# An adapter layer moved into the attention layer ahead of it, with two heads to an output strip

### What does this kernel compute?

```python
x = x + L0_attention(layernorm(x), side, ctx)   # 16 heads of 8; 128 side keys and 120 context keys
x = x + L0_ffn(layernorm(x))                    # 8 experts, top 2, rows routed
x = x + L1_attention(layernorm(x), ctx)         # 16 heads of 8; 120 context keys
x = x + L1_ffn(layernorm(x))                    # the adapter:

def _L1_ffn_ref(x, Wg, bg, W1, W2):             # E = 8, R = 64
    ...
    logits = xf @ Wg.T + bg
    top_gates, top_idx = jax.lax.top_k(logits, K)          # K = 2
    top_gates = jax.nn.softmax(top_gates, axis=-1)
    h = jax.nn.gelu(jnp.einsum('nd,erd->enr', xf, W1), approximate=False)
    eout = SCALING * jnp.einsum('enr,edr->ned', h, W2)
    sel = jnp.take_along_axis(eout, top_idx[:, :, None], axis=1)
    out = jnp.sum(top_gates[:, :, None] * sel, axis=1)
```

### What was edited?

The adapter becomes a set of jobs and VectorE stages within the second attention layer: statistics one group behind, logits and inner layer two behind, gates and second product three behind. Its input stays in `out_t` (four buffers in place of two), and the result is added there and stored from there. The inner layer is computed with its features on partitions, so it isn't transposed afterwards; in return the gates are split into three bf16 parts, transposed and spread over the features by a matrix product. In both layers two heads share a strip of `ps_o`: the weights are (values, ones, zeros) or (zeros, values, ones) of 18 columns, and two products add up in one strip, so OB and the copy before it run twice a group in place of four times. In the second layer the copies XT and AT move from VectorE to ScalarE, and two more steps and a store end it.

```diff
+HIDDEN_UNIT = 5
+HEAD_COLS = DH + 1
+PAIRS = H // 2
...
-    LAST_STEP = NG + 1 if first else NG
+    LAST_STEP = NG + 1 if first else NG + 3
...
     if first:
         jobs = [
-            (0, 2, "MT", 2), (1, 0, "KP", 0), (1, 2, "OB", 3), (2, 0, "XT", 0), (2, 1, "AT", 0), (2, 2, "QP", 0),
-            (3, 0, "OP", 0), (4, 1, "VP", 0), (3, 2, "OB", 0), (5, 0, "MT", 0), (5, 1, "OB", 1), (7, 1, "OB", 2),
+            (0, 2, "MT", 2), (1, 0, "KP", 0), (1, 2, "OB", 1), (2, 0, "XT", 0), (2, 1, "AT", 0), (2, 2, "QP", 0),
+            (3, 0, "OP", 0), (4, 1, "VP", 0), (5, 0, "MT", 0), (5, 1, "OB", 0),
             (4, 0, "RC", 0), (6, 1, "RX", 0), (7, 0, "RQ", 0),]
     else:
         jobs = [
-            (0, 0, "QP", 0), (0, 1, "MT", 2), (1, 0, "KP", 0), (2, 0, "OB", 3), (3, 0, "AT", 0), (5, 0, "OP", 0),
-            (3, 1, "OB", 0), (5, 1, "MT", 0), (6, 1, "VP", 0), (6, 0, "OB", 1), (7, 0, "XT", 0), (7, 1, "OB", 2),]
+            (0, 0, "QP", 0), (0, 1, "FX", 0), (0, 2, "MT", 2), (1, 0, "KP", 0), (1, 1, "OB", 1), (1, 2, "FT", 0),
+            (2, 0, "AT", 0), (2, 1, "FL", 0), (2, 2, "FG", 0), (3, 0, "OP", 0), (3, 1, "FG", 1), (3, 2, "FG", 2),
+            (4, 0, "FG", 3), (5, 0, "FY", 0), (5, 1, "MT", 0), (5, 2, "FY", 2), (6, 0, "OB", 0), (6, 1, "VP", 0),
+            (7, 0, "XT", 0),]
...
-        UNIT = [
-            ("job", 0), ("scores", 0), ("max", 0), ("scores", 1), ("values", 0), ("values", 1), ("job", 1),
-            ("max", 1),]
+        UNITS = [[
+            ("job", 0), ("scores", 0), ("max", 0), ("scores", 1), ("values", 0), ("job", 1), ("values", 1),
+            ("max", 1), ("job", 2),]] * 8
+        UNITS[HIDDEN_UNIT] = [
+            ("hidden", 0), ("hidden", 1), ("values", 0), ("hidden", 2), ("values", 1), ("job", 0), ("hidden", 3),
+            ("max", 0), ("job", 1), ("scores", 0), ("max", 1), ("scores", 1), ("job", 2),]
...
-        ON_ACT = ("QP", "KP", "MT", "RX", "RQ", "RC") + (("XT", "AT") if first else ())
-        ON_DVE = ("VP", "OB", "OP") + (() if first else ("XT", "AT"))
+        ON_ACT = ("QP", "KP", "MT", "XT", "AT", "RX", "RQ", "RC", "FX", "FT")
+        ON_DVE = ("VP", "OB", "OP", "FL", "FG", "FY")
...
+                if not first and (g + -4).exists:
+                    store(g + -4)
...
+            def hidden(f, i):
+                n = hid_no(f, i)
+                act.wait_ge(sc_filled, n + 1)
+                if i == 0:
+                    emptied(act, f + -1, "FG", 3)
+                nc.scalar.activation(ad.hT[:, i], ps_sc[n % NSC][:], ACT.Gelu).then_inc(sc_read, 1)
...
-                    if u % 2 == 0 and gp.exists:
+                    if u % 4 == 0 and gp.exists:
                         act.wait_ge(pv_done, gp.n * UPS + up + 1)
 
-                        wait(act, recip_ready, gp.n * GB + up // 2)
+                        wait(act, misc_filled, job_done(gp + (up // 4 - 1), "OB", 1 - up // 4))
                         nc.scalar.copy(o_sb[:], ps_o[:]).then_inc(o_read, 1)
...
                     for j in range(quarter * 4, quarter * 4 + 4):
-                        h = hf * HALF + j
-                        r, col = 32 * (h % 4), (h // 4) * S
-                        last = mm(ps_o[r:r + DH + 1, col:col + S], v_t[t][p][:, b, h, :],
-                                  p_t[t][u % 2][:, j * S:(j + 1) * S], start=(t == 0), stop=(t == NT - 1))
+                        r, col, pair = 32 * (j % 4), (b % 2 * 2 + hf) * S, b * PAIRS + hf * 4 + j % 4
+                        last = mm(ps_o[r:r + 2 * HEAD_COLS, col:col + S],
+                                  v_t[t][p][:, pair, quarter:quarter + 2].rearrange("k c e -> k (c e)"),
+                                  p_t[t][u % 2][:, j * S:(j + 1) * S],
+                                  start=(quarter == 0 and t == 0), stop=(quarter == 1 and t == NT - 1))
...
+    def take_vector(self, dve, f, name, b, misc):
...
+        if name == "FG":
+            if b == 0:
+                wait(dve, self.misc_filled, self.job_done(f + -1, "FY", 2))
+            return v.tensor_tensor(self.gated[:, b], self.hT[:, b], misc[:], ALU.mult)
+        x3 = self.out_t[f.n % len(self.out_t)][:, b:b + 2].rearrange("s b d -> s (b d)")
+        return v.scalar_tensor_tensor(x3, misc[:, 0:2 * D], SCALING, x3, ALU.mult, ALU.add)
+
+    def hidden(self, i, bank):
+        return self.nc.tensor.matmul(bank[:], self.w1T[:, i * 128:(i + 1) * 128], self.xnT[:], start=True, stop=True)
...
+    def fill(self, pe, f, name, b, misc, ident, ident_bf):
+        mm, transpose = self.nc.tensor.matmul, self.nc.tensor.transpose
+        if name == "FX":
+            pe.wait_ge(self.normed, f.n + 1)
+            for j in range(GB):
+                last = transpose(misc[:, j * S:(j + 1) * S], self.xn[:, j], ident[:])
+        elif name == "FL":
...
+            for j in range(GB):
+                last = mm(misc[:, j * E:(j + 1) * E], self.xnT[:, j * S:(j + 1) * S], self.wgT[:], start=True, stop=True)
+        elif name == "FT":
+            pe.wait_ge(self.parts_ready, f.n + 1)
+            for j in range(GB):
+                last = transpose(misc[0:GATE_ROWS, j * S // 2:(j + 1) * S // 2].bitcast(BF16), self.parts[:, j], ident_bf[:])
+        elif name == "FG":
...
+            picks = self.pick_expert[:].rearrange("p e r -> p (e r)")[:, b * 128:(b + 1) * 128]
+            last = mm(misc[:], picks, self.gT[:], start=True, stop=True)
+        else:
...
+            for j in range(2):
+                for k in range(EC):
+                    last = mm(misc[:, j * D:(j + 1) * D], self.gated[:, k, (b + j) * S:(b + j + 1) * S], self.w2T[:, k],
+                              start=(k == 0), stop=(k == EC - 1))
...
+ADAPTER_STAGES = {
+    (2, 1): [(2, Adapter.pick, 0)], (3, 0): [(2, Adapter.pick, 1)], (3, 1): [(1, Adapter.statistics, 0), (2, Adapter.pick, 2)],
+    (4, 0): [(1, Adapter.statistics, 1), (2, Adapter.pick, 3)], (4, 1): [(1, Adapter.statistics, 2)],
+    (5, 0): [(2, Adapter.weigh, 0)], (5, 1): [(2, Adapter.weigh, 1)], (6, 0): [(2, Adapter.weigh, 2)],
+    (6, 1): [(2, Adapter.split_gates, 0)], (7, 0): [(1, Adapter.normalise, 0), (1, Adapter.normalise, 1)],
+    (7, 1): [(2, Adapter.split_gates, 1)], (0, 0): [(3, Adapter.split_gates, 2)], (0, 1): [(3, Adapter.split_gates, 3)],
+}
...
-        attention_layer(nc, x1, x3, None, None, a["ctx_t"], 1, consts[1], route, stacks, ys)
-    adapter_layer(nc, x3, out, a["wg_t"], a["bg"], a["W1_t"], a["W2_t"])
+        attention_layer(nc, x1, out, None, None, a["ctx_t"], 1, consts[1], route, stacks, ys,
+                        adapter_w=(a["wg_t"], a["bg"], a["W1_t"], a["W2_t"]))
```

More of the change, by code:

```diff
@@ L82, in run_steps, with attention_layer @@
         step(Group(n // 2, n % 2))
-def attention_layer(nc, x_in, x_out, side_t_in, ctx_in, ctx_t_in, layer, consts, route, stacks, ys=None, expert_w=None):
+def attention_layer(nc, x_in, x_out, side_t_in, ctx_in, ctx_t_in, layer, consts, route, stacks, ys=None, expert_w=None,
+                    adapter_w=None):
     first = layer == 0
-    LAST_STEP = NG + 1 if first else NG
+    LAST_STEP = NG + 1 if first else NG + 3
     KEYS = [S, SC] if first else [SC]
@@ L141, in job_group @@
             return 1
-        if name == "RC":
+        if name in ("RC", "FX", "FL"):
             return -2
+        if name in ("FT", "FG", "FY"):
+            return -3
         if name in ("AT", "OP", "RX", "RQ"):
@@ L179, in attention_layer @@
         stats = sb("stats", [S, GB, 6])
-        mv = sb("mv", [S, GB, 2])
-        rstd = sb("rstd", [S, GB])
+        mv_all = sb("mv", [S, GB if first else 2 * GB, 2])
+        rstd_all = sb("rstd", [S, GB if first else 2 * GB])
+        mv, rstd = mv_all[:, 0:GB], rstd_all[:, 0:GB]
         xn = sb("xn", [S, GB, D])
@@ L191, in attention_layer @@
         q_st, k_st = two(lambda p: stacks.of_queries(p)), two(lambda p: stacks.of_keys(p, NK))
-        v_t = [two(lambda p: sb(f"v{t}_{p}", [KEYS[t], GB, H, DH + 1])) for t in range(NT)]
+        v_t = [two(lambda p: sb(f"v{t}_{p}", [KEYS[t], GB * PAIRS, 3, HEAD_COLS])) for t in range(NT)]
         p_t = [two(lambda p: sb(f"p{t}_{p}", [KEYS[t], HALF * S])) for t in range(NT)]
@@ L197, in attention_layer @@
         o_sb = sb("o_sb", [D, 4 * S])
-        rden = sb("rden", [S, H])
+        rden = sb("rden", [S, 2 * PAIRS, 2])
         att = sb("att", [S, GB, H, DH])
         attT = sb("attT", [D, GB * S])
-        out_t = two(lambda p: sb(f"out{p}", [S, GB, D]))
+        NO = 2 if first else 4
+        out_t = [sb(f"out{i}", [S, GB, D]) for i in range(NO)]
         NSC, NMX = 3, 2
@@ L213, in attention_layer @@
             ctx_cast = sem("ctx_cast")
-        stored = two(lambda p: sem(f"stored{p}"))
+        stored = [sem(f"stored{i}") for i in range(NO)]
         if not first:
@@ L237, in attention_layer @@
         CHUNKS = [(t, quarter) for quarter in range(2) for t in range(NT)]
-        sc_no = lambda g, u, i: (g.n * UPS + u) * len(CHUNKS) + i
+        ring = {}
+        for n in range(FIRST_STEP, LAST_STEP + 1):
```

(104 more changed lines are left out.)

388 lines of the change are left out of this document (160 added, 228 removed).

### Where does the old version spend its time?

The page is one execution under the profiler, slowest core; times in us unless marked ns, Lnnn a source line. Parts: engine busy times, 40 slices in busy tenths (PEclk is TensorE's granted clock), DMA queues, the critical chain, the costliest instruction groups (busy, mean ns, idle before and its releaser), DMA issues. The chain is left out here.

```text
span 1628.0 us, 46602 instructions
## 1 busy us (share of the span) xinstructions
PE 1360.8 (84%) x16805; PEld 1122.2 (69%) x16805; DVE 1122.6 (69%) x3395; ACT 874.6 (54%) x1634; POOL 986.7 (61%) x1122
## 2 busy tenths in 40 slices
PE   1789899899999888199999991378898898959999
PEld 0367777777777667199999991157676777747777
DVE  5779788788887775446555553367887887647776
ACT  1367666676666657166666660145565565624444
POOL 4447688778887756644454444888888886012221
PEclk9799999999999989599999995589899999969999
DMA  6667766666666532322222223678788787222221
GB/s 179 190 197 225 215 188 185 186 209 185 187 212 196 178 111 70 139 60 65 65 64 64 66 63 89 164 181 227 209 233 210 214 227 206 89 60 71 77 71 53
DMA packets 197816, 239.32 MB, mean 147 GB/s; under 512 B 39281, under 2 KB 165105, under 8 KB 190433
## 3 DMA queue, kind: packets, MB, share of 16 engines
q1 hardware_dynamic: 164608, 209.51, 42.7%
q0 software_dynamic: 26848, 25.91, 7.6%
q10 hardware_dynamic: 6144, 1.06, 0.4%
HBM read 148.34 MB, written 87.00 MB: 145 GB/s over the span
## 5 line engine op out<-in xcount | busy, mean ns | idle before, releaser
L699 DVE TENSOR_REDUCE L_neg_max<-L_ps_mx 128x2 f32<-128x496 f32 (+1 forms) x768 | 492.5, 659 | 144.8 <-PE L_ps_mx L849 140.8
L578 ACT ACTIVATE L_p<-L_ps_sc 120x512 f32<-120x512 f32 (+1 forms) x768 | 419.7, 598 | 232.4 <-PE L_ps_sc L836 229.5
L849 PE MATMUL L_ps_mx<-stack_k,stack_q 118*128 118x248 bf16 (+1 forms) x2048 | 304.9, 253 | 52.3 <-DMA stack_q<-L_q_rows 27.8
L836 PE MATMUL L_ps_sc<-stack_q,stack_k 122*120 122x128 bf16 (+1 forms) x3072 | 304.6, 224 | 4.8 <-DMA stack_q<-L_mT 3.3
L836 PEld LDWEIGHTS L_ps_sc<-stack_q,stack_k 122*120 122x120 bf16 (+1 forms) x3072 | 245.7, 125 | 68.1 <-issue 38.9
L428 POOL DMA_INDIRECT L_x<-routed_out,route_slots_all x128 | 201.1, 1571 | 49.2 <-issue 31.5
L869 PE MATMUL L_ps_o<-L_p,L_v 120*9 120x128 f32 (+1 forms) x6144 | 228.1, 283 | 3.2 <-ACT L_o_sb L605 2.7
L849 PEld LDWEIGHTS L_ps_mx<-stack_k,stack_q 118*128 118x128 bf16 x2048 | 150.3, 101 | 102.1 <-DVE L_neg_max L699 42.4
L869 PEld LDWEIGHTS L_ps_o<-L_p,L_v 120*9 120x9 f32 (+1 forms) x6144 | 146.5, 92 | 44.5 <-issue 25.8
L1434 DVE TENSOR_TENSOR M_hT<-M_act_a,M_ps_g 128x384 f32<-128x384 f32 x135 | 74.8, 554 | 127.1 <-ACT M_act_a L1394 120.3
L1342 POOL COPY M_w<-stack_q 128x384 f32 x135 | 69.4, 515 | 144.8 <-PE M_ps_y L1375 138.6
(11 more groups left out here) (193 smaller groups left out, 2429.2 us busy)
## 6 DMA issues: line engine op xcount, KB each, us to landing
L_q_rows<-L_q_parts_sb SPq DMA_DIRECT2D x192, 192.0 KB
stack_q<-L_q_rows SPq DMA_DIRECT2D x192, 192.0 KB
stack_k<-L_k_rows SPq DMA_DIRECT2D x96, 372.0 KB
stack_k<-L_k_rows SPq DMA_DIRECT2D x96, 180.0 KB
L_k_rows<-L_k_parts_sb SPq DMA_DIRECT2D x32, 372.0 KB
M_x<-routed_in SPq DMA_DIRECT2D x135, 66.0 KB, 1.8
routed_out<-M_y POOLq DMA_DIRECT2D x135, 64.0 KB
x<-L_out SPq DMA_DIRECT2D x32, 256.0 KB, 4.1
```

The lines of the kernel that those rows point to most:

```text
L578: nc.scalar.activation(p_t[t][u % 2][:, quarter * 4 * S:(quarter + 1) * 4 * S], ps_sc[n % NSC][0:KEYS[t], :], ACT.Exp).then_inc(sc_read, 1)
L699: nc.vector.tensor_reduce(neg_max[:, b, kk * HPB:(kk + 1) * HPB], v, AX.X, ALU.max, negate=True).then_inc(max_read, 1)
L836: last = mm(ps_sc[n % NSC][0:KEYS[t], j * S:(j + 1) * S], k_st[p][:, b // 2, h, b % 2, k0:k0 + KEYS[t]], q_st[p][:, b // 2, h, b % 2], sta ...
L849: last = mm(ps_mx[i % NMX][:, j * NK:(j + 1) * NK], q_st[p][0:TERM_TOP, b // 2, h, b % 2], k_st[p][0:TERM_TOP, b // 2, h, b % 2], start=Tr ...
```

### How long did it take before?

| what | value |
|---|---|
| median of 3 runs | 1624.45 us (1620.97 to 1629.66) |
| profiled execution, its own time | 1629.66 us |
| its span in the trace | 1628.0 us |
| PE busy | 1360.8 us, 84% |
| VectorE (DVE) busy | 1122.6 us, 69% |
| GpSimd (POOL) busy | 986.7 us, 61% |
| ScalarE (ACT) busy | 874.6 us, 54% |
| mean granted clock of TensorE | 0.919 |

### Did it help?

The edit cost 1.4% of the run time.

The changed kernel took 1648.14 us (1638.11 to 1657.95) against 1625.8 us (1618.19 to 1636.26): 1.0138 times the time before, 95% interval 1.0108 to 1.0169. It is slower by 22 us, and 138 us above the forecast.

The account below looks back on a forecast made before the run. The prediction took GpSimd's gathers, then TensorE, to pace the second layer, and TensorE to bind mostly the first and the adapter. It summed 1624 - 200 + 107 - 20 to about 1510 us, range 1470 to 1560.

Parts of the forecast that it names:

- the base of the step: Second attention layer: GpSimd paces steps at 23.6 us during the gathers, then TensorE at 17.2 us, to which 8.7 is added.
- The net of the added work: Second-layer steps: adapter work of about 11 us a group, less two output transpositions, adds net 8.7 us of TensorE.
- Two output transpositions less: Attention steps: half of the output transpositions go, two of 1.12 us, saving 2.24 us of TensorE a step.
- Waits were allowed for: Second-layer steps: VectorE gets some 8 us and in-order waits appear, within 25 to 50 us more over 11 steps.
- The drain: End of the second layer: the last two groups still drain through adapter steps alone, about 25 us.
- The first layer: First attention layer: 2.24 us of TensorE a step go, at most 36 us over 16 steps; 20 us counted.
- the stage's 200 us: After the second attention layer: the separate adapter stage, about 200 us, is removed and its work joins the attention steps.
- The slow case that was named: Second layer: VectorE and two shared banks put TensorE in lockstep waits, steps 35 us, about 1665 us; slower given 0.04.

### Why was the prediction wrong?

It forecast 1510 us: some 200 us of adapter stage removed, 95 to 120 of them given back in longer steps and a drain, 20 won in the first layer. The kernel took 1648.14 us, 1.0138 times the time before.

- **The main cause: TensorE had no room to take the adapter in.** As a stage of its own the adapter took 176.6 us of TensorE for 16 groups, 11.0 each, and near its end kept TensorE busy for 30.0 of 30.0 us; in the second attention layer TensorE was already busy for 21.0 of 24.2 us of a step. Moved inside, it brought the step to 32.3 us of TensorE's work, 11.3 more. Steps became 35.3 to 38.9 us. From the first query projection of the second layer to the sixteenth it took 499.8 us after and 355.8 before, 144 more over 15 steps, where 70 to 95 were forecast for all steps. TensorE's busy time over the kernel was 1360.8 us before and 1362.1 after. With the adapter's two large products read as bf16, one pass in place of two, and everything else as it was, the kernel took 1563.6 us, 0.958 of the time before on the same chip and so some 91 us below the changed kernel: the time of these products lies on the path.
- **The step that failed first: the base of the step.** The prediction took TensorE's pace as 17.2 us, from one step near the end of the second layer, and added 8.7. That made 26, hardly more than the 23.6 us that GpSimd took in any case. But in that late step the input transposition and the projections of queries and keys for groups to come have run out, and the granted clock was 1.00. In a full step TensorE had 21.0 us of work, at a clock of 0.93. GpSimd's 23.6 us hid that TensorE was close behind it.
- **The net of the added work was too low.** 8.7 us of TensorE were forecast (its terms give 8.8), and a step went from 21.0 to 32.3, that is 11.3. The adapter's own products were forecast well: about 11 us, and from the start of each to the start of the next work they took 10.8 at full clock. What was to be saved against them came in only in part. Two output transpositions less gave 1.2, not 2.24: the 1.12 us for four small transpositions had been read at the start of the adapter stage, at a granted clock of 0.50. And the weighted values, which the prediction's sum leaves out, took 1.3 us more. Some 0.5 of that was the clock; in one piece they took 5.5 us, for 5.4 before, so most of the rest likely lies in issuing them in two parts.
- **Waits were allowed for, but not sized.** In two steps of 35.4 us TensorE stood for 3.0 and for 4.6 us, mostly for VectorE: for the normalised rows, and for the bank that VectorE empties only after its search for the two best experts. Where the wait for the rows was 2.9 us, in four steps of nine, VectorE's normalisation took 2.4 us in place of 0.6, beside an addition of GpSimd. With the search put later, the normalisation earlier and the same work the step was mostly 32.8 us at a clock of 1.00, and the kernel took 1608.4 us, 0.983 of the time before. So TensorE took most of the forecast gain, and VectorE's order decided on which side of the old time the kernel ended.
- **Part of the loss has nothing to do with the adapter.** With the new places of the jobs in the second layer and the strips, but the adapter as its own stage, the kernel took 1.0104 times the time before. With the strips alone it was 0.9991, no difference. Normalising early again brought the first of these to 1.0037; the late normalisation is the likely larger part, not shown beyond the intervals, and what else costs time there stays open.
- **The drain was longer.** 25 us were forecast for the last two groups; from the last output projection to the end it is 44 us, with TensorE busy for 31.1 of them at a mean clock of 0.83.
- **The first layer gave less.** 20 us were forecast; the second layer's first query projection starts at 1008.8 us after and 1019.4 before, and at 1014 to 1016 us in the runs with strips and no move, each in one execution. The strips alone didn't change the time of the kernel.
- **What was right:** GpSimd does stop being the pace (its busy share in a step falls from 21.7 of 24.2 us to 21.5 of 35.4), and the stage's 200 us do go. The slow case that was named, steps of 35 us and 1665 us in all, is near what came (its own terms add up to 1641 to 1737). But its reason, waits on VectorE and two shared banks, was 3 to 4.6 us of a step, and changing VectorE's order took 3% off the kernel; TensorE's added work was 11.3 us of a step.

### What carries over to other kernels?

Before a stage is moved into another, compare the busy time of the same engine in both, in full steps: when TensorE is busy for 30 of 30 us in the one and 21 of 24 in the other, overlap brings almost nothing, whichever engine the waits of the host stage name. Read the pace of a step from the middle of a stage, since its last steps lack the work for groups to come. Take what a product adds from the start of one to the start of the next, since the records of consecutive matmuls overlap. And after such a move look at the order of the other engines first: here it was worth 3%, with the same work.

### What did the runs show of the hardware?

A short wait of TensorE may be followed by a lower clock, and need not be. Behind the same wait of 1.2 to 1.3 us in nine steps of one execution, the granted clock of the next 6 us was 1.00 four times, 0.72 three times and 0.50, the level of 1.2 GHz, twice. In the run with VectorE's order changed a wait of 1.6 us was left in most steps, and the clock was 1.00 in eight steps of nine. Nor does a lower clock always cost time: with 6 us at 0.72 a step held 32.3 us of TensorE's work in place of 30.8 and took 35.4 us like the one at full clock; the wait for VectorE later in the step was 1.4 us in place of 2.9. The steps with 6 us near 0.50 took 2.6 to 3.5 us more.

A small VectorE instruction can take far longer beside GpSimd. In the run with the new places and no move of the adapter, the cast of the row maxima to bf16 takes 0.18 us each time at the end of the second layer, where GpSimd has no work left, and 1.36 us in the mean of 21 casts from 1090 to 1350 us. At 1353.78 it took 2.19 us and ended at 1355.97, just as GpSimd's subtraction from 1354.22 ended (1.70 us, 1355.92). In the changed kernel two normalisations took 2.40 us in place of 0.59 beside GpSimd's addition. The Trainium skill's page "SBUF — State Buffer", section "SBUF: two separate sides", says that the two engines share one pair of ports, which goes for a whole instruction to whichever of them starts first; of VectorE's instructions it names those in a two-port mode and those with two inputs in SBUF. The trace agrees as far as the two ends at 1355.9 go; that the cast is such an instruction no run shows, and its record begins ahead of the subtraction's.
